# Who evicts the projection: moving the residual add from VectorE to ScalarE and GpSimd in an attention and expert kernel

## The chip, the cores and the metric

The kernel runs on one core of a Trainium2 chip. The metric is device time in microseconds (us). Engines are called by their short names: PE (TensorE), DVE (VectorE), ACT (ScalarE), POOL (GpSimd) and SP (SyncE). Each runs its own instruction list in order and waits on semaphores. DVE, ACT and POOL work from SBUF; PE writes PSUM, which DVE and ACT read and POOL does not in this kernel.

## The reference, cut to what matters

```python
# x (32,128,256), ctx (32,128,256); 16 heads of 16; 8 experts, 256 -> 1024 -> 256
q = layernorm(x) / 2;  k = ctx / 2;  v = ctx      # 16 ** -0.25 is 1/2
out = softmax(q k^T) v                       # per head
x = x + out @ w_proj.T + b_proj              # the residual the change is about
n = layernorm(x)
e = argmax(n @ Wr.T + br)                    # one expert per token
x = x + relu(n @ W1[e].T + b1[e]) @ W2[e].T + b2[e]
```

## The kernel before, in words

The 4096 tokens are 32 items of 128 rows. The program is a software pipeline written out by hand: `step(s)` runs for s = -7 to 54, and in each step every engine does the piece of every item that has the right lag. `s.has(k)` is true when item s-k exists. Lags: -6 statistics of x (DVE), -5 the root (POOL, L455), -4 the shift (POOL, L436) and the normalised queries (ACT, L512), -3 turning the queries (PE, L586, line `turn_queries`) and copying them out (ACT, L533), -2 first scores (PE, L594) and their row maximum (DVE, L1101), -1 the maximum turned (PE, L704) and added (DVE, L1086), 0 scores again with the maximum taken off (PE, L594) and the exponential (ACT, L522, called Exp(s) below), 1 the weighted values (PE, L738), their eviction (ACT, L508), the division (DVE, L1047 and L1055) and their turning (PE, L586, then ACT, L541), 2 the projection (PE, L781) and the residual add (DVE, L1018), 3 the second layernorm (POOL, L432 to L443, then ACT, L519) and its turning (PE, L586, then ACT, L537), 4 the router's logits (PE, L755) and the choice, 5 the rank of each token within its expert (PE, L748 and L749; DVE, L954), its place `spot_i` (DVE, L984), the running counts `taken` (DVE, L985) and the row written out by an indirect DMA (POOL, L467).

All scores live in one four-bank PSUM tensor, `bank_s`. So within a step the scores with the maximum off, Exp, the first scores of a later item and their row maximum follow each other: each needs the tensor that the one before leaves.

From step 16 on PE also runs one tile of 128 tokens of one expert per step (36 tiles; L602 and L612 for whole tiles, L624 and L640 for tiles of two experts), fed by rows that SP reads back (L350) and by DVE's L1072 and L1080; POOL writes each finished tile by an indirect DMA (L447). From step 13 DVE picks the tile's expert (L966, L981, L991, L1002, L1011, L1021 to L1043). Steps 5 to 15 thus have attention and routing and no expert matmuls, steps 16 to 32 have both, and later steps have tiles only.

What sets the order around the change:

- `xr_sb` (two buffers) holds x again for the residual. SP loads it at L376 after waiting for `x2_done` of the item two before; POOL adds the projection's bias to it at L461.
- ACT's order in a step before: L508, L512, L519 (x2n), L522 (Exp), the first four relus of a tile, L533 (q_t), L537, L541, the rest.
- PE's order in a step before: L738, L748 and L749, L755, L594 (maximum off), L781, L586 (weighed), L704, L586 (queries), L594 (first scores), L586 (x2n; in steps up to 14 it also waits for `q_read`, the end of ACT's L533, since both turn in the same bank), L586 (division's result), then L738 of the next step. From step 15 the queries are turned in the projection's bank and wait for `x2_done`.
- POOL's order before: L432, L436, L442, L443, the tile's indirect DMA L447, L455, L461, the row's indirect DMA L467.

```python
dve.tensor_tensor(r2[:, 0:D], bank_m[:, 0:D], xr_sb[b2_ % 2][:, :], ALU.add).then_inc(x2_done, 1)   # L1018
```

Of the kernel before, what the change touches and what calls it, by code (L numbers as in the profile page):

```python
# [17 lines left out]
P = 128  # L18
# [109 lines left out]
def build(nc, x, ctx_rows, ctx_heads, w_proj_t, b_proj, wr_t, b_r, w1_rows, w2_chunks, b1_cols, b2, consts, out):  # L128
# [4 lines left out]
    with ExitStack() as ctx:  # L133
# [58 lines left out]
        mv1, mv2 = ([sb(f"mv{n}{i}", [P, 2], F32) for i in range(2)] for n in (1, 2))  # L192
        ve1, ve2 = ([sb(f"ve{n}{i}", [P, 1], F32) for i in range(2)] for n in (1, 2))
# [57 lines left out]
        proj_done, x2_done = sem("proj_done"), sem("x2_done")  # L251
# [160 lines left out]
        def _(pool):  # L412
# [12 lines left out]
            def step(s):  # L425
                if s.number == 0:
                    prepare()
                if s.has(3):
                    b = s.item(3)
                    r = row[b % 4]  # L430
                    pool.wait_ge(stats2, CHAIN * (b + 1))
                    pool.tensor_tensor(r[:, D + 1:D + 2], ve2[b % 2][:, :], const("power"), ALU.pow).then_inc(root2, 1)  # L432
# [4 lines left out]
                if s.has(3):  # L437
                    b = s.item(3)
                    r = row[b % 4]
                    pool.wait_ge(root2, b + 1)  # L440
                    pool.wait_ge(number_set, NUMBERS if b < 4 else NUMBERS + b - 3)
                    pool.tensor_tensor(r[:, D:D + 1], r[:, D:D + 1], const("round"), ALU.add).then_inc(number_set, 1)  # L442
                    pool.tensor_scalar(r[:, D + 2:D + 3], mv2[b % 2][:, 0:1], r[:, D + 1:D + 2], -1.0, ALU.mult, ALU.mult).then_inc(shift2, 1)  # L443
                if s.has_tile(2):
                    i = s.tile(2)
                    pool.wait_ge(y_read, 2 * (i + 1))
                    pool.indirect_dma_start(  # L447
                        out=out_rows, out_offset=bass.IndirectOffsetOnAxis(ap=t_id[i % 2][:, 0:1], axis=0),
                        in_=t_out[i % 2][:, :], in_offset=None, bounds_check=TOK - 1, oob_is_err=False).then_inc(t_done[i % 2], 16)
                if s.has(-5):  # L450
                    b = s.item(-5)
                    pool.wait_ge(stats1, CHAIN * (b + 1))
                    if b >= 2:
                        pool.wait_ge(norm1, b - 1)
                    pool.tensor_tensor(rs1[b % 2][:, :], ve1[b % 2][:, :], const("power"), ALU.pow).then_inc(root1, 1)  # L455
                if s.has(1):
                    b = s.item(1)
                    if b == 0:
                        pool.wait_ge(consts_in, CONSTS_IN)
                    pool.wait_ge(xr_in[b % 2], 16 * (b // 2 + 1))  # L460
                    pool.tensor_tensor(xr_sb[b % 2][:, :], xr_sb[b % 2][:, :], b_proj_sb[:, :], ALU.add).then_inc(xr_ready, 1)  # L461
                if s.has(5):
                    b = s.item(5)
                    pool.wait_ge(number_set, NUMBERS + b + 1)
                    pool.wait_ge(shift2, b + 1)
                    pool.wait_ge(place_done, b + 1)
                    pool.indirect_dma_start(  # L467
                        out=routed, out_offset=bass.IndirectOffsetOnAxis(ap=spot_i[b % 4][:, 0:1], axis=0),
                        in_=row[b % 4][:, :], in_offset=None).then_inc(row_out[b % 4], 16)
            for n in range(FIRST, LAST + 1):  # L470
                step(Step(n))
# [7 lines left out]
        def _(act):  # L479
# [25 lines left out]
            def step(s):  # L505
# [3 lines left out]
                if s.has(-4):  # L509
# [4 lines left out]
                                   ACT.Identity, bias=nm1[b % 2][:, 0:1], scale=rs1[b % 2][:, 0:1]).then_inc(norm1, 1)  # L514
                if s.has(3):
# [56 lines left out]
        def _(pe):  # L572
# [133 lines left out]
            def turn_queries(s):  # L706
# [15 lines left out]
            def step(s):  # L722
# [18 lines left out]
                if s.has(5):  # L741
# [30 lines left out]
                if s.has(2):  # L772
# [48 lines left out]
                if s.has(3):  # L821
# [5 lines left out]
                    else:  # L827
# [3 lines left out]
                        elif s.has(2):  # L831
                            pe.wait_ge(x2_done, s.item(2) + 1)
# [28 lines left out]
        def _(dve):  # L861
# [77 lines left out]
            def step(s):  # L939
                if s.number == 1:  # L940
                    prepare()
                n1, n2, n4, n5, nw = (s.has(lag) for lag in (1, 2, 4, 5, -6))
                b1_, b2_, b4, b5, bw = (s.item(lag) for lag in (1, 2, 4, 5, -6))
# [38 lines left out]
                if n5:  # L982
                    dve.wait_ge(place, b5 + 1)
                    dve.tensor_scalar(spot_i[b5 % 4][:, :], spot_f[:, :], float(E // 2 * REGION), None, ALU.add).then_inc(place_done, 1)  # L984
                    dve.tensor_tensor(taken[:, :], taken[:, :], h5, ALU.add).then_inc(taken_done, 1)  # L985
# [20 lines left out]
                if n4:  # L1006
                    dve.wait_ge(choice, 3 * b4 + 3)
                    dve.tensor_scalar(hot[b4 % 2][:, :], const("expert"), top_f[:, 0:1], None, ALU.is_equal).then_inc(hot_done, 1)
                if pk:
                    dve.wait_ge(pick, pn + 4)  # L1010
                    dve.tensor_scalar(chosen[0:1, :], const("expert")[0:1, :], most_f[0:1, 0:1], None, ALU.is_equal).then_inc(pick, 1)  # L1011
                if n2:
                    r2 = row[b2_ % 4]
                    dve.wait_ge(proj_done, b2_ + 1)
                    dve.wait_ge(xr_ready, b2_ + 1)
                    if b2_ >= 4:
                        dve.wait_ge(row_out[b2_ % 4], 16 * (b2_ // 4))
                    dve.tensor_tensor(r2[:, 0:D], bank_m[:, 0:D], xr_sb[b2_ % 2][:, :], ALU.add).then_inc(x2_done, 1)  # L1018
# [5 lines left out]
                if n2:  # L1024
                    dve.wait_ge(x2_done, b2_ + 1)
                    if b2_ >= 1:
                        dve.wait_ge(stats2, CHAIN * b2_)
                    dve.bn_stats(st2[:, :], r2[:, 0:D]).then_inc(stats2, 1)
# [7 lines left out]
                if n2:  # L1036
                    dve.wait_ge(stats2, CHAIN * b2_ + 1)
                    if b2_ >= 2:
                        dve.wait_ge(shift2, b2_ - 1)
                    dve.bn_aggr(mv2[b2_ % 2][:, :], st2[:, :]).then_inc(stats2, 1)  # L1040
# [124 lines left out]
```

## Time and profile before

| | |
|---|---|
| median of 3 runs | 526.3 us (526.05 to 527.54) |
| profiled execution's own time | 527.34 us |
| its span | 524.9 us |
| PE, DVE, ACT, POOL busy | 496.9, 321.5, 276.7, 150.5 us |
| mean granted TensorE clock | 0.987 of full |
| DMA | 93.38 MB, mean 178 GB/s |

The span is from the first to the last instruction of the trace; the own time of the execution has some 2.4 us around it. Busy times of different engines overlap, so none of them is a part of a sum. The step time, from one Exp to the next on ACT, is the ruler used here: it is 6.92 us in steps 5 to 13 and 13.8 us in most steps from 17 to 29.

### The profile page before, as it was taken

Reading aid. Unit: us, or ns where it says so; the run is one execution under the profiler, and the core shown is the slowest. Engines: PE = TensorE matmul, PEld = TensorE weight load, DVE = VectorE, ACT = ScalarE, POOL = GpSimd, SP = SyncE. Lnnn points to the kernel's source line nnn. Section 1 sums busy time; section 2 is a strip of 40 time slices with the busy share of each in tenths; the row PEclk is TensorE's granted clock in tenths of the full one; section 3 lists DMA queues with packets and bytes.
Section 4 is the critical chain, followed back from the end, with each engine's and each line's share of the span. In section 5 each row is a group of like instructions: output and inputs, shape, how many; then the busy total and the mean of one; then the engine's idle time right before and its main releaser. Section 6 shows DMA issues by size and latency. Waiting matters only on the chain. (4 is left out here: it accounts for less than half of the span.)

```text
span 524.9 us, 16730 instructions
## 1 busy us (share of the span) xinstructions
PE 496.9 (95%) x5807; PEld 402.7 (77%) x5807; DVE 321.5 (61%) x1518; ACT 276.7 (53%) x660; POOL 150.5 (29%) x274
## 2 busy tenths in 40 slices
PE   8679999998999999999999999999999899999992
PEld 8567777786888888888888888898999855555451
DVE  6668888897755566555555555444446658777420
ACT  3456667774654444554555444444333437675761
POOL 3323555534323333323332222223221101010111
PEclk9899999998999999999999999999999999999997
DMA  6565666758644464657444435436788634544200
GB/s 195 163 190 179 203 190 206 249 179 317 205 133 142 149 235 145 235 163 243 155 154 155 153 134 214 134 122 216 279 286 280 214 130 160 174 147 182 102 4 0
DMA packets 38480, 93.38 MB, mean 178 GB/s; under 512 B 5757, under 2 KB 24448, under 8 KB 32640
## 3 DMA queue, kind: packets, MB, share of 16 engines
q1 hardware_dynamic: 34848, 83.40, 47.9%
q0 software_dynamic: 3264, 8.66, 4.4%
q8 instruction: 48, 0.79, 0.6%
q10 hardware_dynamic: 288, 0.28, 0.2%
q14 instruction: 32, 0.26, 0.1%
HBM read 82.40 MB, written 10.43 MB: 177 GB/s over the span
## 5 line engine op out<-in xcount | busy, mean ns | idle before, releaser
L612 PE MATMUL second<-w_sb,hid 128*128 x400 | 96.4, 384 | 1.0 <-issue 1.0
L447 POOL DMA_INDIRECT out<-t_out,t_id x36 | 36.7, 1020 | 183.7 <-DVE t_id L1094 183.7
L594 PE MATMUL scores<-w_all 32*128 32x128 f32 x2048 | 76.8, 287 | 9.9 <-DVE w_all L1101 5.5
L489 ACT ACTIVATE hid<-hidden,b_now 128x128 f32<-128x128 f32 x164 | 46.7, 368 | 71.6 <-PE hidden L602 71.6
L594 PEld LDWEIGHTS scores<-w_all 32*128 32x128 f32 x2048 | 64.9, 190 | 23.8 <-issue 16.3
L522 ACT ACTIVATE p_t<-scores 128x2048 f32<-128x2048 f32 x32 | 60.1, 1877 | 38.7 <-PE scores L594 38.7
L602 PE MATMUL hidden<-t_nt,w_now 128*128 128x128 f32 x656 | 79.9, 275 | 0.0
L612 PEld LDWEIGHTS second<-w_sb,hid 128*128 128x128 f32 x400 | 72.1, 190 | 9.6 <-issue 1.9
L1101 DVE TENSOR_REDUCE w_all<-scores 128x16 f32<-128x2048 f32 x32 | 73.2, 2286 | 7.5 <-PE scores L594 6.8
L602 PEld LDWEIGHTS hidden<-t_nt,w_now 128*128 128x128 f32 x656 | 77.1, 192 | 0.4
L461 POOL TENSOR_TENSOR w_all<-w_all,b_proj_sb 128x256 f32<-128x256 f32 x32 | 23.2, 725 | 87.6 <-DMA w_all<-in_x 87.6
L1018 DVE TENSOR_TENSOR w_all<-mixed,w_all 128x256 f32<-128x256 f32 x32 | 13.6, 425 | 52.2 <-PE mixed L781 52.2
L640 PE MATMUL second<-w_sb,hid 128*64 x176 | 39.8, 379 | 0.8 <-ACT hid L497 0.8
L640 PE MATMUL second<-w_now,hid 128*64 128x256 f32 x176 | 39.8, 379 | 0.0
L467 POOL DMA_INDIRECT routed<-w_all,spot_i x32 | 33.0, 1033 | 21.7 <-DVE spot_i L984 16.2
L640 PEld LDWEIGHTS second<-w_sb,hid 128*64 128x64 f32 x176 | 24.0, 137 | 17.6 <-issue 6.8
L781 PE MATMUL mixed<-w_proj_sb,w_all 128*128 128x256 f32 x128 | 36.7, 410 | 0.0
L432 POOL TENSOR_TENSOR w_all<-ve,cst 128x1 f32<-128x1 f32 x32 | 18.1, 565 | 60.5 <-DVE ve L1050 60.4
L738 PE MATMUL weighed<-p_t,w_all 128*17 128x128 f32 x1024 | 35.0, 278 | 0.0
L502 ACT ACTIVATE w_now<-w_sb 128x1024 f32 x22 | 23.2, 1055 | 18.0 <-PE second L640 18.0
L497 ACT ACTIVATE hid<-scores,b_more 128x64 f32<-128x64 f32 x88 | 32.5, 373 | 0.0
L497 ACT ACTIVATE hid<-scores,b_now 128x64 f32<-128x64 f32 x88 | 31.9, 364 | 0.0
(137 smaller groups left out, 926.2 us busy)
## 6 DMA issues: line engine op xcount, KB each, us to landing
w_now<-in_w_rows SPq DMA_DIRECT2D x36, 1024.0 KB, 5.6
w_all<-in_x SPq DMA_DIRECT2D x64, 128.0 KB, 3.1
w_all<-in_ctx_heads SPq DMA_DIRECT2D x32, 256.0 KB, 3.2
w_sb<-in_w_chunks SPq DMA_DIRECT2D x16, 512.0 KB, 5.0
w_all<-in_w_rows SPq DMA_DIRECT2D x8, 1024.0 KB, 8.4
w_all<-in_ctx_rows SPq DMA_DIRECT2D x32, 136.0 KB, 3.1
t_in<-routed SPq DMA_DIRECT2D x25, 136.0 KB, 2.2
t_in<-routed SPq DMA_DIRECT2D x22, 68.0 KB, 2.1
```

The lines of the kernel that those rows point to most:

```text
L447: pool.indirect_dma_start(out=out_rows, out_offset=bass.IndirectOffsetOnAxis(ap=t_id[i % 2][:, 0:1], axis=0), in_=t_out[i % 2][:, :], in_o ...
L467: pool.indirect_dma_start(out=routed, out_offset=bass.IndirectOffsetOnAxis(ap=spot_i[b % 4][:, 0:1], axis=0), in_=row[b % 4][:, :], in_off ...
L489: act.activation(hid[i % 2][:, n, :], src[:, c, :], ACT.Relu, bias=b1_now[i % 2][:, n:n + 1]).then_inc(hid_read, 1)
L497: act.activation(hid[i % 2][:, n, band(j)], bank_s[:, 4 + n, band(j)], ACT.Relu, bias=b1[i % 2][:, n:n + 1]).then_inc(mixed_read, 1)
L522: act.activation(p_t[:, :, :], bank_s[:, :, :], ACT.Exp, scale=SCALE).then_inc(exp_done, 1)
L594: last = pe.matmul(bank_s[:, PER * j + g, :], left[rows, g, :], right[rows, g, :], start=True, stop=True)
L602: last = pe.matmul(bank[:, c, :], w1_now[i % 3][:, k, f:f + P], t_nt[i % 2][:, k, :], start=(k == 0), stop=(k == KC - 1))
L612: last = pe.matmul(bank_y[:, 0:D], hid[i % 2][:, n, :], w2, start=(n == 0), stop=(n == FC - 1))
L640: last = pe.matmul(bank_y[band(j), 0:D], hid[i % 2][:, n, band(j)], w2, start=(n == 0), stop=(n == FC - 1))
L738: last = pe.matmul(bank_v[32 * j:32 * j + DH + 1, P * g:P * g + P], v_one[b % 2][:, h, :], p_t[:, h, :], start=True, stop=True)
L781: last = pe.matmul(bank_m[:, 0:D], o_t[:, c, :], w_proj_sb[:, c, :], start=(c == 0), stop=(c == KC - 1))
L1101: dve.tensor_reduce(smax[:, :, DH:DH + PER], bank_s[:, :, :].rearrange("p (j g) s -> p j g s", j=GROUPS), AX.X, ALU.max).then_inc(row_max, 1)
```

## The change

The residual add is taken from DVE. ACT copies the projection from PSUM into a new SBUF buffer `proj_sb` (one buffer), and POOL adds it to `xr_sb`. `spot_i` and `taken` move from DVE to POOL. The statistics of the residual (`bn_stats`, `bn_aggr`, the epsilon add) move from DVE's step of lag 2 to its step of lag 3, ahead of the division. POOL's order and ACT's order in a step change: POOL now does L436's shift, `spot_i`, `taken`, the row's indirect DMA, the tile's indirect DMA, the bias add, the second layernorm's three operations, the root of lag -5, and the residual add last; ACT does x2n after Exp and the copy of the projection behind it. PE's waits on `x2_done` become waits on `proj_read`, the end of ACT's copy.

```diff
 # POOL, in the new order (L436's shift stands ahead of all this)
+                if s.has(5):
+                    b = s.item(5)
+                    pool.wait_ge(place, b + 1)
+                    pool.tensor_scalar(spot_i[b % 4][:, :], spot_f[:, :], float(E // 2 * REGION), None, ALU.add).then_inc(place_done, 1)
+                    pool.tensor_tensor(taken[:, :], taken[:, :], hot[b % 2][:, :], ALU.add).then_inc(taken_done, 1)
                 if s.has(5):
...
                     pool.indirect_dma_start(
                         out=routed, out_offset=bass.IndirectOffsetOnAxis(ap=spot_i[b % 4][:, 0:1], axis=0),
                         in_=row[b % 4][:, :], in_offset=None).then_inc(row_out[b % 4], 16)
+                if s.has_tile(2):
...
+                if s.has(1):
...
+                    pool.tensor_tensor(xr_sb[b % 2][:, :], xr_sb[b % 2][:, :], b_proj_sb[:, :], ALU.add).then_inc(xr_ready, 1)
+                if s.has(3):
...
+                    pool.wait_ge(stats2, CHAIN * (b + 1))
+                    pool.tensor_tensor(r[:, D + 1:D + 2], ve2[b % 2][:, :], const("power"), ALU.pow).then_inc(root2, 1)
+                    pool.wait_ge(root2, b + 1)
+                    pool.wait_ge(number_set, NUMBERS if b < 4 else NUMBERS + b - 3)
+                    pool.tensor_tensor(r[:, D:D + 1], r[:, D:D + 1], const("round"), ALU.add).then_inc(number_set, 1)
+                    pool.tensor_scalar(r[:, D + 2:D + 3], mv2[b % 2][:, 0:1], r[:, D + 1:D + 2], -1.0, ALU.mult, ALU.mult).then_inc(shift2, 1)
+                if s.has(-5):
...
+                    pool.tensor_tensor(rs1[b % 2][:, :], ve1[b % 2][:, :], const("power"), ALU.pow).then_inc(root1, 1)
+                if s.has(2):
+                    b = s.item(2)
+                    pool.wait_ge(xr_ready, b + 1)
+                    pool.wait_ge(proj_read, b + 1)
+                    if b >= 4:
+                        pool.wait_ge(row_out[b % 4], 16 * (b // 4))
+                    pool.tensor_tensor(row[b % 4][:, 0:D], proj_sb[:, :], xr_sb[b % 2][:, :], ALU.add).then_inc(x2_done, 1)
 # ACT
+                if s.has(0):
+                    act.wait_ge(shifted_done, s.item(0) + 1)
+                    act.activation(p_t[:, :, :], bank_s[:, :, :], ACT.Exp, scale=SCALE).then_inc(exp_done, 1)
                 if s.has(3):
                     b = s.item(3)
                     r = row[b % 4]
                     act.wait_ge(shift2, b + 1)
                     act.activation(x2n[:, :], r[:, 0:D], ACT.Identity, bias=r[:, D + 2:D + 3], scale=r[:, D + 1:D + 2]).then_inc(norm2, 1)
-                if s.has(0):
-                    act.wait_ge(shifted_done, s.item(0) + 1)
-                    act.activation(p_t[:, :, :], bank_s[:, :, :], ACT.Exp, scale=SCALE).then_inc(exp_done, 1)
+                if s.has(2):
+                    b = s.item(2)
+                    act.wait_ge(proj_done, b + 1)
+                    if b >= 1:
+                        act.wait_ge(x2_done, b)
+                    act.activation(proj_sb[:, :], bank_m[:, 0:D], ACT.Copy).then_inc(proj_read, 1)
 # PE: turning in the projection's bank (in two places)
-                    pe.wait_ge(x2_done, s.item(2) + 1)
+                    pe.wait_ge(proj_read, s.item(2) + 1)
 # PE: before the rank matmuls, and before the projection
+                    if b >= 1:
+                        pe.wait_ge(taken_done, b)
...
+                    if b >= 1:
+                        pe.wait_ge(proj_read, b)
 # PE: before the final count
+                    if s.has_full(-PICK_AHEAD):
+                        pe.wait_ge(pick, PICK * s.tile(-PICK_AHEAD) + 2)
 # DVE
-                    dve.tensor_scalar(spot_i[b5 % 4][:, :], spot_f[:, :], float(E // 2 * REGION), None, ALU.add).then_inc(place_done, 1)
-                    dve.tensor_tensor(taken[:, :], taken[:, :], h5, ALU.add).then_inc(taken_done, 1)
...
+                    if b4 >= 2:
+                        dve.wait_ge(taken_done, b4 - 1)
                     dve.tensor_scalar(hot[b4 % 2][:, :], const("expert"), top_f[:, 0:1], None, ALU.is_equal).then_inc(hot_done, 1)
+                if n3:
+                    dve.wait_ge(x2_done, b3 + 1)
...
+                    dve.bn_stats(st2[:, :], row[b3 % 4][:, 0:D]).then_inc(stats2, 1)
...
+                    dve.bn_aggr(mv2[b3 % 2][:, :], st2[:, :]).then_inc(stats2, 1)
...
+                    dve.tensor_scalar(ve2[b3 % 2][:, :], mv2[b3 % 2][:, 1:2], EPS, None, ALU.add).then_inc(stats2, 1)
-                    dve.tensor_tensor(r2[:, 0:D], bank_m[:, 0:D], xr_sb[b2_ % 2][:, :], ALU.add).then_inc(x2_done, 1)
```

## Rows read from the trace of the kernel before

**Rows 1.** Windows (us; busy us by engine with instruction counts; clock, DMA share, GB/s).
```profile
60.00:90.00 30.00, 29.12 (x512) 23.92 (x515) 24.96 (x91) 21.37 (x30) 15.10 (x30) 1.00 0.65 197
...
145.00:300.00 155.00, 155.00 (x1903) 135.89 (x1896) 90.69 (x433) 78.80 (x176) 49.64 (x86) 1.00 0.52 173
```

**Rows 2.** Timeline, Exp of steps 11 and 12 (start, length, engine, line).
```profile
94.23 1.88 ACT L522 ACTIVATE p_t<-scores 128x2048 f32<-128x2048 f32 x1 [0.38 <-PE scores L594]
...
101.14 1.88 ACT L522 ACTIVATE p_t<-scores 128x2048 f32<-128x2048 f32 x1 [0.38 <-PE scores L594]
```

**Rows 3.** Timeline, PE and DVE between these two.
```profile
96.16 1.17 PE L594 MATMUL scores<-w_all 32*128 32x128 f32 x32
...
97.26 0.44 PE L586 MATMUL second<-cst,w_all 128*128 128x128 f32 x2
...
99.12 0.59 PE L755 MATMUL mixed<-wr_sb,w_all 128*128 128x8 f32 x4
...
99.84 0.08 DVE L954 DVE_READ_ACCUMULATOR2_ANT spot_f<- 128x1 f32 x1
...
99.92 1.17 PE L594 MATMUL scores<-w_all 32*128 32x128 f32 x32 [0.20 <-DVE w_all L1101]
```

**Rows 4.** Timeline, ACT between these two.
```profile
96.25 0.60 ACT L533 ACTIVATE w_all<-second 128x512 f32<-128x512 f32 x1
...
97.74 0.38 ACT L537 ACTIVATE w_all<-second 128x256 f32<-128x256 f32 x1 [0.89 <-PE second L586]
...
99.69 0.59 ACT L512 ACTIVATE w_all<-w_all,nm,rs 128x256 f32<-128x256 f32 x1
...
100.18 0.59 ACT L519 ACTIVATE w_all<-w_all 128x256 f32<-128x256 f32 x1
```

**Rows 5.** Timeline, POOL, DVE and SP of steps 11 and 12.
```profile
93.28 0.73 POOL L461 TENSOR_TENSOR w_all<-w_all,b_proj_sb 128x256 f32<-128x256 f32 x1 [1.83 <-DMA w_all<-in_x]
...
93.45 0.57 DVE L985 TENSOR_TENSOR taken<-taken,hot 128x8 bf16<-128x8 bf16 x1
...
94.36 1.06 POOL L467 DMA_INDIRECT routed<-w_all,spot_i  x1 [0.36 <-issue]
...
95.72 0.33 SPq L376 DMA_DIRECT2D w_all<-in_x  x1
...
96.65 0.57 POOL L432 TENSOR_TENSOR w_all<-ve,cst 128x1 f32<-128x1 f32 x1 [1.23 <-DVE ve L1050]
...
97.61 0.25 POOL L443 TENSOR_SCALAR w_all<-mv,w_all 128x1 f32<-128x1 f32 x1
```

**Rows 6.** Timeline, POOL of step 14.
```profile
117.41 1.06 POOL L467 DMA_INDIRECT routed<-w_all,spot_i  x1 [0.16 <-issue]
118.51 0.58 POOL L432 TENSOR_TENSOR w_all<-ve,cst 128x1 f32<-128x1 f32 x1
```

**Rows 7.** The line L376, its transfers' landing times.
```profile
DMA to landing us min/median/max: 2.2/3.2/5.1
```

**Rows 8.** Timeline, Exp of steps 14, 15 and 16, and PE between them.
```profile
115.17 1.88 ACT L522 ACTIVATE p_t<-scores 128x2048 f32<-128x2048 f32 x1 [0.38 <-PE scores L594]
...
119.74 0.41 PE L586 MATMUL hidden<-cst,w_all 128*128 128x128 f32 x2 [1.09 <-DVE w_all L1086]
...
121.94 2.09 PE L594 MATMUL scores<-w_all 32*128 32x128 f32 x32 [0.20 <-DVE w_all L1101]
...
124.06 1.88 ACT L522 ACTIVATE p_t<-scores 128x2048 f32<-128x2048 f32 x1 [1.28 <-PE scores L594]
...
133.02 1.88 ACT L522 ACTIVATE p_t<-scores 128x2048 f32<-128x2048 f32 x1 [0.16 <-PE scores L594]
```

**Rows 9.** Windows, the stretch of the slower clock.
```profile
122.00:125.00 3.00, 3.00 (x35) 2.60 (x36) 1.49 (x17) 1.72 (x3) 0.43 (x1) 0.50 0.99 316
```

**Rows 10.** Timeline, ACT and PE of step 18.
```profile
162.52 0.60 PE L586 MATMUL mixed<-cst,w_all 128*128 128x128 f32 x4
...
162.80 1.14 ACT L489 ACTIVATE hid<-hidden,b_now 128x128 f32<-128x128 f32 x4 [1.46 <-PE hidden L602]
```

More of the change, by code:

```diff
@@ L192, in build @@
         mv1, mv2 = ([sb(f"mv{n}{i}", [P, 2], F32) for i in range(2)] for n in (1, 2))
+        proj_sb = sb("proj_sb", [P, D], F32)
         ve1, ve2 = ([sb(f"ve{n}{i}", [P, 1], F32) for i in range(2)] for n in (1, 2))
@@ L250, in build @@
         recip_done, o_done, o_turned, o_read = sem("recip_done"), sem("o_done"), sem("o_turned"), sem("o_read")
-        proj_done, x2_done = sem("proj_done"), sem("x2_done")
+        proj_done, proj_read, x2_done = sem("proj_done"), sem("proj_read"), sem("x2_done")
         stats2, root2, shift2, norm2 = sem("stats2"), sem("root2"), sem("shift2"), sem("norm2")
@@ L427, in step @@
                     prepare()
[L428 to L432, printed above, removed]
                 if s.has(-4):
@@ L436, in step @@
                     pool.tensor_scalar(nm1[b % 2][:, :], mv1[b % 2][:, 0:1], rs1[b % 2][:, 0:1], -1.0, ALU.mult, ALU.mult).then_inc(shift1, 1)
[L437 to L461, printed above, removed]
+                if s.has(5):
[3 more added lines that the diff above has]
+                    pool.tensor_tensor(taken[:, :], taken[:, :], hot[b % 2][:, :], ALU.add).then_inc(taken_done, 1)
                 if s.has(5):
@@ L469, in step @@
                         in_=row[b % 4][:, :], in_offset=None).then_inc(row_out[b % 4], 16)
+                if s.has_tile(2):
+                    i = s.tile(2)
+                    pool.wait_ge(y_read, 2 * (i + 1))
+                    pool.indirect_dma_start(
+                        out=out_rows, out_offset=bass.IndirectOffsetOnAxis(ap=t_id[i % 2][:, 0:1], axis=0),
+                        in_=t_out[i % 2][:, :], in_offset=None, bounds_check=TOK - 1, oob_is_err=False).then_inc(t_done[i % 2], 16)
+                if s.has(1):
+                    b = s.item(1)
+                    if b == 0:
+                        pool.wait_ge(consts_in, CONSTS_IN)
+                    pool.wait_ge(xr_in[b % 2], 16 * (b // 2 + 1))
+                    pool.tensor_tensor(xr_sb[b % 2][:, :], xr_sb[b % 2][:, :], b_proj_sb[:, :], ALU.add).then_inc(xr_ready, 1)
+                if s.has(3):
+                    b = s.item(3)
+                    r = row[b % 4]
+                    pool.wait_ge(stats2, CHAIN * (b + 1))
[5 more added lines that the diff above has]
+                if s.has(-5):
+                    b = s.item(-5)
+                    pool.wait_ge(stats1, CHAIN * (b + 1))
+                    if b >= 2:
+                        pool.wait_ge(norm1, b - 1)
+                    pool.tensor_tensor(rs1[b % 2][:, :], ve1[b % 2][:, :], const("power"), ALU.pow).then_inc(root1, 1)
[6 more added lines that the diff above has]
+                    pool.tensor_tensor(row[b % 4][:, 0:D], proj_sb[:, :], xr_sb[b % 2][:, :], ALU.add).then_inc(x2_done, 1)
             for n in range(FIRST, LAST + 1):
@@ L831, in step @@
                         elif s.has(2):
-                            pe.wait_ge(x2_done, s.item(2) + 1)
+                            pe.wait_ge(proj_read, s.item(2) + 1)
                         else:
@@ L941, in step @@
                     prepare()
-                n1, n2, n4, n5, nw = (s.has(lag) for lag in (1, 2, 4, 5, -6))
-                b1_, b2_, b4, b5, bw = (s.item(lag) for lag in (1, 2, 4, 5, -6))
+                n1, n3, n4, n5, nw = (s.has(lag) for lag in (1, 3, 4, 5, -6))
+                b1_, b3, b4, b5, bw = (s.item(lag) for lag in (1, 3, 4, 5, -6))
                 pk, i = s.has_full(-PICK_AHEAD), s.tile(-PICK_AHEAD)
@@ L1023, in step @@
                     dve.tensor_scalar(spare_f[0:1, :], most[0:1, 0:1], 0.0, float(SPARE), ALU.is_le, ALU.mult).then_inc(pick, 1)
[L1024 to L1028, printed above, removed]
                 if pk:
@@ L1035, in step @@
                     dve.tensor_copy(tile_expert[0:1, i:i + 1], most_f[0:1, :]).then_inc(picked, 1)
[L1036 to L1040, printed above, removed]
                 if pk:
```

17 lines of the change are left out of this document (6 added, 11 removed).

## The prediction

> **What bounds the kernel now.** I read the windows first. PE is busy 29.12 of 30 us in the steps of attention alone, and 155.00 of 155.00 us in the steps that also run an expert tile [rows 1]. So from step 17 to 32 nothing can be won; only a new wait can cost. Then I read the timeline of steps 5 to 13. From one Exp to the next are 101.14 - 94.23 = 6.91 us [rows 2]. Within it Exp (1.88) is followed by the first scores at 96.16, these by the row maximum, this by the next scores at 99.92, which waited 0.20 us for the maximum [rows 3], these by Exp: a loop through the one score tensor. PE has those 0.20 us to spare and hardly more, so the step has two near limits, the score loop and PE's own list. Last, the steps at the seam: PE waits 1.09 us for DVE's L1086 in step 14, then its clock is at the lower of its levels, 1.2 GHz, around 122 to 125 us, and its scores take 2.09 us in place of 1.17 [rows 3, 8, 9]. Step 15 repeats the wait (8.96 us to the next Exp, the one before 8.89).
>
> **The change, part by part.** I follow the step of type 5 to 13, with 0 at the end of the logits on PE (99.12 + 0.59 = 99.71) [rows 3].
>
> DVE. It loses the add behind the projection, `spot_i` and `taken` (0.57 us here [rows 5]); the statistics keep their number and come earlier, from a residual that was ready a step ago. DVE is then early for everything; in a step of type 5 to 13 that is worth at most the 0.20 us, since the score loop stays.
>
> POOL. This is where I expect the loss. Before, the row's indirect DMA and the bias add came last in POOL's step, and the second layernorm's three operations came first, for an x2n that ACT did late. Now ACT does x2n directly behind Exp, ahead of q_t; PE's turning of x2n waits for q_t; and what x2n waits for (`shift2`) stands in POOL behind `spot_i`, `taken`, the row DMA and the bias add, which all wait for the rank of this same step. The chain, in us after the logits' end:
> - DVE's accumulator read ends at 99.84 + 0.08, so 0.21 [rows 3]; POOL starts 0.07 later, 0.28 (a wake: PE's scores end at 101.09 and Exp starts at 101.14, 0.05 [rows 2, 3]; I take 0.05 to 0.1).
> - `spot_i` and `taken` on POOL: no row shows them. The nearest is L443, 0.25 for 128x1, and the smallest they could cost is not much under it; the far end is the power, 0.57 [rows 5]. I take 0.20 each, since an add of one constant does less than L443: 0.68.
> - POOL's idle ahead of the row DMA: 0.36 in this step, 0.16 in step 14 [rows 5, 6]. I take 0.40, since in the same steps it follows an operation on whose end it waits: 1.08.
> - The row DMA occupies POOL from start to next start 118.51 - 117.41 = 1.10 [rows 6]: 2.18.
> - Bias add 0.73 [rows 5], its data landed by then (below): 2.91. Power 0.57: 3.48; the number's add, not over L443's 0.25, taken as 0.16: 3.64; L443 0.25: 3.89; ACT wakes at 3.96.
>
> Exp ends at 101.14 + 1.88 - 99.71 = 3.31, so ACT now stands idle 0.65 us. Then x2n, 100.18 - 99.69 = 0.49 to the next start; the projection's copy, of L537's shape (0.38), 0.28 to the next start (the overlap of 0.10 as between L512 and L519); q_t 0.60 [rows 4]: 5.33. PE starts x2n's turning at 5.38; from there to the logits' end it took 99.71 - 97.26 = 2.45 [rows 3]. The new step is 7.83 us in place of 6.92: +0.91. In it PE would wait about 0.8 us for q_t.
>
> Here the Trainium skill bears: Perfetto Trace Analysis, section GPSIMD Engine Instruction, says that a GpSimd span in a profile is unreliable and should be timed from start to next start. The row DMA's span is 1.06 and its start-to-start 1.10, so by either the sum is the same within 0.04 here; had the next operation started far earlier than the span's end, the chain would have been shorter.
>
> How many steps: the chain needs lag 5, so it sets the intervals from Exp(5) to Exp(14), nine, 9 x 0.91 = 8.2. Steps 3 and 4 have x2n and the copy ahead of q_t but no row DMA: +0.1 each, 0.2. At the seam the same chain takes the place of the wait for L1086: the interval 14 to 15 becomes 7.8 for 8.89, -1.1, and 15 to 16, with a tile's turning of 0.3 in it, 8.1 for 8.96, -0.8 [rows 8].
>
> Steps 17 to 31, 15 of them. `proj_read` must be there when PE turns the queries at 162.52; Exp ended at 162.80 - 1.46 = 161.34 [rows 10]. x2n and the copy end 0.49 + 0.38 = 0.87 later, 162.21, if `shift2` is in time, and both fit in ACT's idle 1.46. POOL has a second indirect DMA ahead of the bias add there; by the same terms `shift2` comes near Exp's end, so 0.3 us of cover. If it is gone each tenth costs 15 x 0.1 = 1.5. I put 0.7 down for the few steps where the bias add's data comes late.
>
> The loads of x for the residual (L376) now start after POOL's add: ACT's copy ends at 4.45 + 0.38 = 4.83, POOL adds until 5.6, SP issues at 5.7. With 3.2 us to landing the data is there at 8.9, or 1.1 in the next step, under the 2.18 at which POOL wants it; with the longest, 5.1, at 3.0, which would add 0.8 [rows 7]. The transfers of k and v just ahead of it are long done by then, so I leave it at nothing.
>
> The rule of the Trainium skill that speaks against the change is the lock of the shared port pair (SBUF — State Buffer, section SBUF: two separate sides): a VectorE instruction with two SBUF inputs and a GpSimd one that reads SBUF shut each other out for the whole instruction. The trace agrees: `taken` took 0.57 us beside POOL's L461 and ended with it [rows 5]. With 32 more adds of 0.73 us on POOL it could hold DVE up to 0.7 us in a step, 0 in this sum because DVE's list is early.
>
> Sum: 8.2 + 0.2 - 1.1 - 0.8 + 0.7 = +7.2. Against the profiled execution: span 524.9 + 7.2 = 532.1, own time 527.34 + 7.2 = 534.5. That execution is 1.04 over the median of 526.3, so I forecast 533.5.
>
> The ends of the unknowns: with 0.16 us ahead of the row DMA and wakes of 0.05 the step is 7.5, and the sum 9 x 0.6 + 0.2 - 1.4 - 1.2 = +3.0, or 529.3. With both small operations at 0.57 and 0.2 more ahead of the DMA the step is 8.8, and the sum 9 x 1.9 + 0.2 + 0 + 0.2 + 1.5 = +19, or 545; I hold this end for unlikely, as only the power shows such a price.
>
> **The rivals.**
> - Faster: POOL's chain is hidden under Exp. It decides at 3.31: the chain (3.96) must be 0.65 shorter. For it: POOL is busy only half of the stretch [rows 1], and the row DMA might let the next operation in sooner when that is not a power. Against it: the 1.10 from start to start [rows 6]. Then the step is 7.0, limited by ACT's x2n and copy ahead of q_t (9 x 0.1), and DVE's earlier L1086 takes away the seam's waits, 8.89 to 7.0 and 8.96 to 7.3 [rows 8]: 0.9 + 0.2 - 1.9 - 1.7 = -2.5, or 523.8.
> - No difference: the chain is late by half, step 7.3: 9 x 0.4 + 0.2 - 1.6 - 1.4 = +0.8, or 527.
> - Slower still: PE's clock. PE's wait of some 0.8 us now comes in every step, and after 1.09 in one it went to 1.2 GHz, after the same wait a step later not [rows 8, 9]. A fall costs at least 2.09 - 1.17 = 0.92 on the scores alone. With one in every second step, five or six more: 533.5 + 5 = 538.5.
>
> **How the numbers follow.** My forecast (529 to 537) 0.54; clock falls 0.18; no difference 0.15; faster 0.13. Under 0.3% (1.6 us) no change can be told: faster is below 524.7, slower above 527.9. Slower 0.72, same 0.15, faster 0.13. The range runs from 526 to 541; it leaves out the faster case and the far end of the small operations' price.
>
> **What would show it.** Right: Exp to Exp near 7.8 us in steps 5 to 13; ACT's x2n waiting for POOL behind each of these Exps; PE's turning of x2n waiting for q_t; no wait for L1086 in steps 14 and 15; steps of 13.8 unchanged. Wrong: x2n directly behind Exp, or a step of 6.9 to 7.1. POOL's start-to-start from `spot_i` to the bias add tells which term was off (1.9 forecast).

## The result: slower, and by three times the forecast

The kernel before took 526.9 us (median of 6 runs, 525.8 to 528.6), the changed one 548.8 us (6 runs, 545.8 to 552.0). The ratio is 1.042, 95% interval 1.039 to 1.045. The forecast was 533.5 us with a range of 526 to 541, so the direction was right and the size was not. The profiled execution took 549.23 us, its span is 547.4; before, the span was 524.9. The sum below explains these 22.5 us of span.

The start of Exp in each step marks the steps, as in [rows 2]. All times are us of the two profiled executions:

| stretch | before | after | difference | forecast |
|---|---|---|---|---|
| start of the span to Exp(1) | 25.11 | 27.56 | +2.45 | 0 |
| Exp(1) to Exp(5) | 27.60 | 27.54 | -0.06 | +0.2 |
| Exp(5) to Exp(14), 9 intervals | 62.46 | 72.31 | +9.85 | +8.2 |
| Exp(14) to Exp(15) | 8.89 | 11.87 | +2.98 | -1.1 |
| Exp(15) to Exp(16) | 8.96 | 8.67 | -0.29 | -0.8 |
| Exp(16) to Exp(18) | 26.45 | 26.86 | +0.41 | 0 |
| Exp(18) to Exp(29), 11 intervals | 151.79 | 157.93 | +6.14 | +0.7 |
| Exp(29) to Exp(31) | 26.32 | 26.32 | 0 | 0 |
| Exp(31) to the end | 187.32 | 188.34 | +1.02 | 0 |

The waits of the changed kernel, longest totals of PE and two of ACT and POOL (engine, line waited for: us in total, times, longest):

```profile
PE second L602 <- ACT w_all L549: 17.7, 12, 3.1
PE mixed L602 <- ACT proj_sb L538: 5.6, 13, 0.8
...
ACT w_all L532 <- POOL w_all L466: 39.9, 30, 5.7
...
POOL routed L443 <- issue: 21.1, 32, 0.8
POOL w_all L457 <- DMA w_all<-in_x: 19.4, 5, 6.2
```

PE has two new waits: 12 times for the copy of the queries (L549), 13 times for the copy of the projection (L538). Both copies stand behind ACT's x2n (L532), and that waits for `shift2` of POOL's L466 in 30 of 32 steps. The row `POOL routed L443 <- issue` is the one to remember: 32 times POOL stands idle some 0.65 us ahead of the row's DMA, and no releaser is named.

The timeline of the changed kernel: a step of attention alone (it answers to [rows 2 to 5]), the seam (to [rows 8]) and a step with a tile (to [rows 10]):

```profile
101.64 0.59 PE L773 MATMUL mixed<-wr_sb,w_all 128*128 128x8 f32 x4
...
102.53 0.24 POOL L436 TENSOR_SCALAR spot_i<-spot_f 128x1 uint32<-128x1 f32 x1 [2.05 <-DVE spot_f L976]
102.74 0.19 POOL L437 TENSOR_TENSOR taken<-taken,hot 128x8 bf16<-128x8 bf16 x1
103.59 1.08 POOL L443 DMA_INDIRECT routed<-w_all,spot_i  x1 [0.65 <-issue]
104.70 0.74 POOL L457 TENSOR_TENSOR w_all<-w_all,b_proj_sb 128x256 f32<-128x256 f32 x1
105.39 0.59 POOL L462 TENSOR_TENSOR w_all<-ve,cst 128x1 f32<-128x1 f32 x1
106.06 0.19 POOL L465 TENSOR_TENSOR w_all<-w_all,cst 128x1 f32<-128x1 f32 x1
106.22 0.27 POOL L466 TENSOR_SCALAR w_all<-mv,w_all 128x1 f32<-128x1 f32 x1
...
106.52 0.60 ACT L532 ACTIVATE w_all<-w_all 128x256 f32<-128x256 f32 x1 [1.23 <-POOL w_all L466]
...
107.29 0.59 ACT L549 ACTIVATE w_all<-second 128x512 f32<-128x512 f32 x1
...
108.02 0.41 PE L602 MATMUL second<-cst,w_all 128*128 128x128 f32 x2 [1.51 <-ACT w_all L549]
...
109.64 0.59 PE L773 MATMUL mixed<-wr_sb,w_all 128*128 128x8 f32 x4
...
124.89 0.65 SPq L377 DMA_DIRECT2D w_all<-in_x  x1
...
130.32 0.72 POOL L457 TENSOR_TENSOR w_all<-w_all,b_proj_sb 128x256 f32<-128x256 f32 x1 [1.62 <-DMA w_all<-in_x]
...
133.62 0.41 PE L602 MATMUL second<-cst,w_all 128*128 128x128 f32 x2 [3.10 <-ACT w_all L549]
...
137.12 2.09 PE L610 MATMUL scores<-w_all 32*128 32x128 f32 x32
...
186.44 0.24 POOL L436 TENSOR_SCALAR spot_i<-spot_f 128x1 uint32<-128x1 f32 x1 [6.92 <-DVE spot_f L976]
...
187.49 1.10 POOL L443 DMA_INDIRECT routed<-w_all,spot_i  x1 [0.65 <-issue]
188.89 1.00 POOL L449 DMA_INDIRECT out<-t_out,t_id  x1 [0.30 <-issue]
...
189.16 1.88 ACT L527 ACTIVATE p_t<-scores 128x2048 f32<-128x2048 f32 x1 [2.40 <-PE scores L610]
...
191.43 0.27 POOL L466 TENSOR_SCALAR w_all<-mv,w_all 128x1 f32<-128x1 f32 x1
...
191.74 0.60 ACT L532 ACTIVATE w_all<-w_all 128x256 f32<-128x256 f32 x1 [0.70 <-POOL w_all L466]
...
192.75 0.63 PE L602 MATMUL mixed<-cst,w_all 128*128 128x128 f32 x4 [0.37 <-ACT proj_sb L538]
```

Read the first part from the logits to the logits: 109.64 - 101.64 = 8.00 us, the new step. The chain is the one of the forecast, link by link, POOL to ACT to PE. In the seam the load of x lands late, POOL's bias add waits 1.62 us for it, and PE 3.10 us in place of the 1.51 us of the steps before; then PE's scores take 2.09 us. In the steps with a tile two indirect DMAs stand between `spot_i` and `shift2`, and x2n starts 0.70 us after ACT was free. The forecast had named steps of 13.8 us unchanged as a sign of being right; they are 14.36 us.

A window shows the clock of the seam (busy us by engine with counts; clock, DMA share, GB/s), as [rows 9] did for the kernel before:

```profile
134.00:140.80 6.80, 6.80 (x77) 5.36 (x76) 3.44 (x26) 3.30 (x5) 2.71 (x6) 0.50 0.88 282
```

PE was at 1.2 GHz for 6.8 us right behind its wait of 3.10 us; before, the stretch at that level in the seam was half as long, 122.0 to 125.4. Both kernels have a second such stretch near 20 us, and the changed one a third, from 7.7 to 11.1.

### The profile page after: what moved, and what is told of

The parts are those of the page before. It is cut to its first block and busy times, and to the rows that moved or that the text cites. A ratio compares the mean times of both kernels' runs of the same rounds, so it can differ in the third digit from the quotient of the medians.

```text
span 547.4 us, 16850 instructions
## 1 busy us (share of the span) xinstructions
PE 498.9 (91%) x5807; PEld 404.2 (74%) x5807; DVE 327.7 (60%) x1422; ACT 284.1 (52%) x692; POOL 190.2 (35%) x370
## 5 line engine op out<-in xcount | busy, mean ns | idle before, releaser
L436 POOL TENSOR_SCALAR spot_i<-spot_f 128x1 uint32<-128x1 f32 x32 | 7.6, 236 | 147.9 <-DVE spot_f L976 147.9
L443 POOL DMA_INDIRECT routed<-w_all,spot_i x32 | 35.1, 1097 | 21.1 <-issue 21.1
L976 DVE CUSTOM_DVE_ANT_0 spot_x<-mixed,hot 128x8 f32<-128x8 f32 x32 | 5.3, 166 | 59.7 <-PE mixed L773 58.1
L532 ACT ACTIVATE w_all<-w_all 128x256 f32<-128x256 f32 x32 | 19.2, 599 | 39.9 <-POOL w_all L466 39.9
L602 PE MATMUL second<-cst,w_all 128*128 128x128 f32 x96 | 16.3, 283 | 18.1 <-ACT w_all L549 17.7
```

What stands on the lines that cost most here:

```text
L443: pool.indirect_dma_start(out=routed, out_offset=bass.IndirectOffsetOnAxis(ap=spot_i[b % 4][:, 0:1], axis=0), in_=row[b % 4][:, :], in_off ...
```

## The experiments

Theory P: the added time is POOL's chain `spot_i` to `shift2` and nothing else; each operation taken off it gives its price back. The rivals are written with each run. The kernel before was run again beside each group of experiments, and each ratio is to those runs: 525.9 us for the first four, 526.6 for the next three, 526.3 for the last two. Kernels are named by what they do; "the changed kernel" is what each edit starts from, except where another is named.

**Both indirect DMAs last in POOL's step.**

```
POOL's step, changed kernel: nm | spot_i, taken | row DMA | tile DMA | bias add | layernorm 2 | rs1 | residual add
here:                        nm | spot_i, taken | bias add | layernorm 2 | rs1 | residual add | row DMA | tile DMA
```

> The changed kernel with POOL's two indirect DMAs moved to the end of its step, behind the residual add; all else as changed. Theory P (POOL's list sets the step): the 0.65 + 1.11 us of the row DMA leave the chain in steps 5 to 13, and 0.30 + 1.0 more leave it in steps 18 to 28, so the step goes from 8.00 to 7.0-7.2 and from 14.36 to 13.80, and the seam interval 14 to 15 from 11.9 to 8-9. Total 525 to 530 us. Rival A (ACT's two operations ahead of q_t cost the step by themselves): steps of 5 to 13 stay at or over 7.6, steps 18 to 28 at 14.1 or more; total over 538 us. Rival X (the late load of x for the residual sets it): steps 5 to 13 at 7.6 to 8 with POOL's bias add waiting for the DMA; total over 535 us.

Measured: 531.8 us (528.1 to 534.2), ratio to the kernel before 1.009 (1.007 to 1.012). It is 5.9 us over the kernel before, where the changed kernel was 21.9 over: 16 us are back by order alone. That falls short of the 525 to 530 of Theory P, while the times of both rivals, 535 or more, are out. Intervals of steps 5 to 13 are 7.05 to 7.48 us, those of 18 to 28 13.79 to 13.82. This profile also has no fall of the clock at the seam. What is left is the wait of the second rival, which the DMAs had hidden, as the timeline of this kernel shows:

```profile
119.94 0.73 POOL L443 TENSOR_TENSOR w_all<-w_all,b_proj_sb 128x256 f32<-128x256 f32 x1 [2.43 <-DMA w_all<-in_x]
...
121.72 0.60 ACT L532 ACTIVATE w_all<-w_all 128x256 f32<-128x256 f32 x1 [1.87 <-POOL w_all L452]
...
123.22 0.41 PE L602 MATMUL second<-cst,w_all 128*128 128x128 f32 x2 [2.15 <-ACT w_all L549]
```

The bias add now waits for the load of x in 22 steps, 36.7 us in all (5 times and 19.4 us in the changed kernel). Its wait is passed on to ACT and PE, since `shift2` is queued behind it.

**Only the tile's DMA last.**

```
here: nm | spot_i, taken | row DMA | bias add | layernorm 2 | rs1 | residual add | tile DMA
```

> The changed kernel with only the tile's indirect DMA (absent before step 18) moved to the end of POOL's step. Theory P: steps 5 to 13 stay at 8.00, steps 18 to 28 go from 14.36 back to 13.80, so 6 to 7 us less than the changed kernel, 542 us. Rival A (ACT's copy ahead of PE's turning of the queries is what costs 0.55 in steps 18 to 28): no difference to 548.8 us. If the row DMA's own gap and length suffice to make it late there, steps of 14.1 would be seen.

Measured: 540.1 us (539.7 to 541.6), ratio 1.025 (1.022 to 1.029), 8.7 us under the changed kernel (6 to 7 were forecast). Intervals 6 to 13 stay at 8.00, those of 18 to 28 fall from 14.36 to 13.79. Its timeline in a step with a tile:

```profile
187.94 1.88 ACT L527 ACTIVATE p_t<-scores 128x2048 f32<-128x2048 f32 x1 [2.40 <-PE scores L610]
...
188.89 0.27 POOL L460 TENSOR_SCALAR w_all<-mv,w_all 128x1 f32<-128x1 f32 x1
...
189.71 0.59 ACT L532 ACTIVATE w_all<-w_all 128x256 f32<-128x256 f32 x1
```

`shift2` ends at 189.16, 0.66 us before Exp does (189.82), and x2n waits for nothing. So the row's DMA makes the steps with attention alone longer, and the tile's DMA, together with it, those with a tile.

**One more power ahead of the row's DMA**, its result used by nothing.

```
+ pool.tensor_tensor(idle_f[:, b:b + 1], const("round"), const("power"), ALU.pow)   # behind taken
```

> The changed kernel with one idle power of 128x1 on POOL between the running counts and the row DMA, once per step with a row (its result is not used). Theory P: each of the nine intervals of steps 5 to 13 grows by its 0.57 us, to 8.57, and steps 18 to 28 to 14.9; 21 x 0.57 = 12 us more, 560 to 562 us. If POOL's list has slack in one of the two stretches, that stretch does not grow (5 or 7 us more in all); if in both, no difference. If the idle of 0.65 us before the row DMA is time POOL spends ahead of it anyway, the power may be hidden in it and nothing grows.

Measured: 548.9 us (546.7 to 549.1), ratio 1.041 (1.037 to 1.045): no more than the changed kernel. From interval 8 on the steps grew by 0.05 us, not by 0.56. The timeline of this kernel says why:

```profile
110.61 0.24 POOL L437 TENSOR_SCALAR spot_i<-spot_f 128x1 uint32<-128x1 f32 x1 [2.05 <-DVE spot_f L978]
110.82 0.19 POOL L438 TENSOR_TENSOR taken<-taken,hot 128x8 bf16<-128x8 bf16 x1
110.98 0.56 POOL L439 TENSOR_TENSOR idle_f<-cst 128x1 f32<-128x1 f32 x1
111.73 1.09 POOL L445 DMA_INDIRECT routed<-w_all,spot_i  x1 [0.19 <-issue]
```

The power went into the idle time ahead of the DMA, which shrank from 0.65 to 0.19. So most of this idle is no price of POOL's queue: the DMA starts 111.73 - 110.85 = 0.88 us after `spot_i` is written though POOL works meanwhile. In the changed kernel, where it does not, it is 103.59 - 102.77 = 0.82. Over all 32 row DMAs the shortest such distance is 0.81 in the kernel before and 0.80 in the changed one (30 of the 32 there lie between 0.81 and 0.83). The kernel before had shown it all along, in a row that the forecast didn't read (its timeline; it belongs beside [rows 5]):

```profile
93.40 0.14 DVE L984 TENSOR_SCALAR spot_i<-spot_f 128x1 uint32<-128x1 f32 x1
```

94.36 - 93.54 = 0.82. The 0.36 and 0.16 us of idle in [rows 5, 6] were the rest of that distance, behind a bias add that had covered part of it.

**Places and running counts back on DVE**, the rest as changed.

```
- pool.tensor_scalar(spot_i[b % 4][:, :], spot_f[:, :], float(E // 2 * REGION), None, ALU.add)
- pool.tensor_tensor(taken[:, :], taken[:, :], hot[b % 2][:, :], ALU.add)
+ dve.tensor_scalar(spot_i[b5 % 4][:, :], spot_f[:, :], float(E // 2 * REGION), None, ALU.add)
+ dve.tensor_tensor(taken[:, :], taken[:, :], h5, ALU.add)
```

> The changed kernel with spot_i and taken back on DVE, where they were. Theory P: the row DMA then waits for DVE's spot_i, which comes as late as POOL's, so the step stays at 7.8 to 8.0 and the total within 3 us of 548.8. If the two small operations and the wait on them (0.24 + 0.19 + the 0.65 of idle) are the part that was mis-sized, the step falls to 7.3 to 7.6 and the total to 541 to 544 us.

Measured: 554.2 us (553.0 to 556.2), ratio 1.052 (1.048 to 1.056), 5 us over the changed kernel; neither of the two times forecast came. The distance holds with another writer (its timeline):

```profile
105.45 0.13 DVE L1001 TENSOR_SCALAR spot_i<-spot_f 128x1 uint32<-128x1 f32 x1
...
106.41 1.06 POOL L438 DMA_INDIRECT routed<-w_all,spot_i  x1 [3.31 <-DVE spot_i L1001]
```

106.41 - 105.58 = 0.83. From the end of DVE's accumulator read (105.05) to the row DMA it is 1.36 us here and 103.59 - 102.44 = 1.15 in the changed kernel, as DVE comes to `spot_i` only 0.40 us after that read, behind other work. The steps with a tile grew too, to 14.65 us in most. The clock falls to 1.2 GHz at 76.7 and 110.9 as well, where the changed kernel has no fall. Moving the places to POOL was, given the rest of the change, a gain.

**The kernel before with the places and counts on POOL**, and nothing else of the change.

```
  (POOL, ahead of the row DMA, last in its step)
+ pool.tensor_scalar(spot_i[b % 4][:, :], spot_f[:, :], float(E // 2 * REGION), None, ALU.add)
+ pool.tensor_tensor(taken[:, :], taken[:, :], hot[b % 2][:, :], ALU.add)
```

> The kernel before with only spot_i and taken moved to POOL, right ahead of the row DMA, which still comes last in POOL's step; PE's and DVE's new waits on the counts with them. Theory P: nothing late stands behind the row DMA, so steps 5 to 13 stay at 6.9 and steps 18 to 28 at 13.8; total within 1 us of before, at best 1 us under it through DVE's 0.3 us of relief in steps 14 and 15. Rival: the ranks' new wait on POOL's counts holds PE, steps over 7.0 and the total 2 us or more over before.

Measured: 525.8 us (524.7 to 528.7) beside 526.6, ratio 0.998 (0.997 to 1.000): no difference that can be told. The idle ahead of the row DMA is 0.65 to 0.67 us in 31 of 32 steps here also (0.82 in one), and costs nothing: steps 5 to 12 stay at 6.92, since nothing that the step needs is queued behind it.

**Layernorm and residual add first, then the bias add, DMAs last.** The loads of x no longer stand ahead of `shift2`.

```
here: nm | spot_i, taken | layernorm 2 | rs1 | residual add | bias add | row DMA | tile DMA
```

> The kernel with both indirect DMAs last (first experiment) and in addition POOL's bias add moved from ahead of the second layernorm's three operations to behind the residual add, so that x2n no longer waits for the load of x. Theory: the irregular steps (7.2 to 7.5 in steps 8 to 13, 8.64 and 9.21 at the seam), where POOL waited up to 2.4 us for that load ahead of ACT's x2n, go: steps 5 to 13 all at 7.05, the seam at 7.5 to 8 and 8 to 8.5; total 2 to 3 us under the 531.8 of the first experiment. Rival: the load is only late because DMA engines are loaded and the wait moves to the residual add or to the next step, then no difference.

Measured: 531.2 us (529.1 to 533.3), ratio 1.009 (1.006 to 1.012). That is the rival's outcome, no difference to the first experiment's 531.8. Intervals to step 11 are 6.84 to 7.15 (one of 7.37), but 12 to 13 is 8.99, 13 to 14 8.55. The timeline of this kernel shows a wait of another kind:

```profile
108.14 0.72 POOL L459 TENSOR_TENSOR w_all<-proj_sb,w_all 128x256 f32<-128x256 f32 x1 [2.81 <-DMA routed<-w_all,spot_i]
...
110.86 0.27 POOL L432 TENSOR_SCALAR nm<-mv,rs 128x1 f32<-128x1 f32 x1
...
111.17 0.60 ACT L522 ACTIVATE w_all<-w_all,nm,rs 128x256 f32<-128x256 f32 x1 [2.52 <-POOL nm L432]
...
113.58 1.17 PE L610 MATMUL scores<-w_all 32*128 32x128 f32 x32 [1.86 <-ACT p_t L527]
```

The residual add writes one of four row buffers, and the DMA that last read this buffer had been issued only a step earlier, last in POOL's list. These DMAs took up to 7.8 us to land (median 3.1); this one was issued at 100.53, beside one load of 1 MB and one of 0.5 MB. The add waits 2.81 us, the next number of the statistic (L432) comes late behind it and the row DMA, and so do the normalised queries (L522) and Exp. The interval behind, 13 to 14, has the clock at 1.2 GHz from some 115 to 119 us.

**The same with ACT's copy of the projection behind its copy of the queries** in the steps up to 14.

```
- (ahead of the queries' copy)  act.activation(proj_sb[:, :], bank_m[:, 0:D], ACT.Copy)
+ (behind it, steps to 14)      act.activation(proj_sb[:, :], bank_m[:, 0:D], ACT.Copy)
```

> As the one with the bias add behind, and in steps up to 14 ACT's copy of the projection behind q_t in place of ahead of it. Theory A' (the last 0.13 us of the step are the copy, and x2n, ahead of q_t): 9 steps go from 7.05 to 6.92, another 1.2 us less, 526 to 528 us in all, equal to before within a few tenths or under it through the seam. Rival: 7.05 stays, as x2n's 0.49 alone is enough, or the residual add then comes too late for the load of x.

Measured: 531.0 us (529.4 to 533.1), ratio 1.009 (1.006 to 1.012), no better. The early steps are 6.84 us, from 6 on 7.04 (one 7.37), and 12 to 13 and 13 to 14 take 9.23 and 9.43: here the residual add waits 3.21 us for a row's DMA, and the clock is at 1.2 GHz from some 115 to 122 us. Taking the copy's 0.26 us off the path to PE bought nothing while POOL's L432 stood behind the row DMA: in its timeline ACT's L522 waits for that, not for the copy.

```profile
57.59 1.20 POOL L471 DMA_INDIRECT routed<-w_all,spot_i  x1 [0.18 <-issue]
58.84 0.28 POOL L432 TENSOR_SCALAR nm<-mv,rs 128x1 f32<-128x1 f32 x1
...
59.15 0.60 ACT L522 ACTIVATE w_all<-w_all,nm,rs 128x256 f32<-128x256 f32 x1 [1.14 <-POOL nm L432]
```

**Layernorm first, the row's DMA right behind it**, with the copies as changed.

```
here: nm | spot_i, taken | layernorm 2 | row DMA | rs1 | residual add | bias add | tile DMA
```

> Same operations as the changed kernel; only POOL's order is another: number of the statistic, places, layernorm chain, row DMA, second shift, residual sum of the second layer, bias add, tile DMA. Theory P (what stands on the chain after the projection's logits sets steps 5 to 13; the row DMA left the step too late when it stood behind the bias add, so the residual add of the next step waited 2.81 us for it): with the row DMA some 3 us earlier that wait goes. Steps 5 to 13 at 7.0 to 7.05 us each, with none of the 9 us steps at 12 and 13; the interval 14 to 15 at 7.2 to 8; steps 18 to 28 at 13.8. Total 525 to 528 us. Rival R (the large load of weights that lands during steps 12 and 13 delays POOL's or DVE's transfers wherever they stand): an interval of more than 8 us remains at 12 or 13 and the total is 529 to 532. Rival S (a row DMA in the middle of the order costs its fixed lag on POOL and moves it to the second layer's residual sum): steps 7.4 or more, total 532 and above.

Measured: 528.1 us (526.3 to 529.2), ratio 1.003 (1.001 to 1.005). It is the changed kernel's work in another order, and 1.8 us over the kernel before in place of 21.9. Steps 5 to 13 take 6.94 to 7.06 (two 7.37), the long ones at 12 and 13 are gone, 14 to 15 is 7.21, 15 to 16 8.81, and the clock has no fall at the seam. In no step does the residual add wait for a row's DMA now. Rivals R and S fall; the time is at the upper end of the 525 to 528 forecast.

**The same with the copy behind the queries.**

> As the kernel with the layernorm chain first, and ACT's copy of the projection behind its copy of the queries in steps up to 14. Theory P: the copy (0.36 us) leaves the chain, steps 5 to 13 at 6.84 to 6.95 us, total 524 to 527 us, within 1.5 us of the kernel with the layernorm chain first alone, less by up to 1. Rival R: a step above 8 us remains at 12 or 13 and the total is 529 or more. Rival S: steps 7.3 or more.

Measured: 524.0 us (522.5 to 525.5) beside 526.3, ratio 0.994 (0.992 to 0.997). This beats the kernel before by 0.6%. It is 4.1 us under the last one, where 1 at most was forecast; the two profiled executions lie only 2.0 apart (steps 5 to 13 are 2.2 shorter, the seam 0.4 longer), and the rest is not explained. Its timeline of one step:

```profile
93.97 1.88 ACT L527 ACTIVATE p_t<-scores 128x2048 f32<-128x2048 f32 x1 [0.57 <-PE scores L616]
...
95.65 0.27 POOL L446 TENSOR_SCALAR w_all<-mv,w_all 128x1 f32<-128x1 f32 x1
95.95 0.60 ACT L532 ACTIVATE w_all<-w_all 128x256 f32<-128x256 f32 x1
96.24 1.09 POOL L452 DMA_INDIRECT routed<-w_all,spot_i  x1 [0.32 <-issue]
...
99.31 0.26 POOL L432 TENSOR_SCALAR nm<-mv,rs 128x1 f32<-128x1 f32 x1
99.60 0.60 ACT L522 ACTIVATE w_all<-w_all,nm,rs 128x256 f32<-128x256 f32 x1
...
100.81 1.88 ACT L527 ACTIVATE p_t<-scores 128x2048 f32<-128x2048 f32 x1 [0.60 <-PE scores L616]
```

`shift2` ends at 95.92 and Exp at 95.85: ACT goes straight on. The statistic's number (L432) is ready at 99.57, just as the normalised queries (L522) start at 99.60. From Exp to Exp it is 6.84 us, 0.08 less than before, in eleven of the intervals to 13; the intervals 14 to 15 and 15 to 16 sum to 16.45 us in place of 17.85. These are 0.9 + 1.4 us, and 16 to 17 gives 0.26 back. The seam's part can't be put down to the removed wait for DVE's L1086 [rows 8] alone: the kernel before ran there at 1.2 GHz from 122.0 to 125.4, its scores taking 2.09 and its projection 1.83 us, and this profile has no fall there, with 1.17 and 1.13. That alone is 1.62 us. Whether the wait that is gone also kept the clock up is argued, not shown. The interval 15 to 16 still has PE waiting 1.59 us, now for ACT's copy of the projection, which in step 15 stands ahead of the queries' copy again.

## Why the prediction was wrong

- **Views and bounds of the kernel before**: as read. PE had 0.2 us to spare in the steps of attention, and a new wait of 1.51 us there made the step 1.08 us longer.
- **The chain**: the right one, and in the right order. PE's turning of x2n waits for L549, and ACT's x2n for POOL, as forecast. Term by term, in us after the logits' end (102.23 in the changed kernel): `spot_i` starts at 0.30 (forecast 0.28); row DMA 1.36 (1.08); bias add 2.47 (2.18), so 1.11 for the DMA as read; power 3.16 (2.91); number 3.83 (3.48); x2n 4.29 (3.96); PE 5.79 (5.38); next logits' end 8.00 (7.83). PE's wait for q_t is 1.51 us, where about 0.8 was forecast.
- **The step that failed first: "POOL's idle ahead of the row DMA, I take 0.40".** It is 0.65 in this place, since the DMA starts 0.81 to 0.83 us after the end of the operation that writes its indices. The two small operations cost 0.41 together, as forecast, but only `spot_i` counts, since the distance starts at its end (0.30 + 0.24 + 0.82 = 1.36); `taken` hides inside it. Idle time of an engine had been read as a property of the engine, while it was the rest of a distance from another instruction. The power costs 0.67 from start to start and not 0.57, a second and smaller miss. PE's part came 0.24 shorter (2.21 for 2.45) and hid most of both. The stretch came to +9.85 for +8.2; this error alone would have left the time in the range.
- **The step that failed most: "by the same terms `shift2` comes near Exp's end", and with it "I put 0.7 down" for steps 17 to 31.** Steps 18 to 28 alone measured 6.14. The forecast's terms from `spot_i` to `shift2` with a second indirect DMA are 0.80 + 1.10 + 1.10 + 0.73 + 0.57 + 0.16 + 0.25 = 4.71 us, a sum it did not write down. The timeline of the kernel before, two rows of which stand below, leaves 161.35 - 156.72 = 4.63 for it, from 0.07 behind the accumulator's read (156.57 + 0.08) to Exp's end (159.47 + 1.88). So by these terms `shift2` comes 0.1 late, and the 0.3 of cover on PE's side (162.52 - 162.21) hides that.

```profile
156.57 0.08 DVE L954 DVE_READ_ACCUMULATOR2_ANT spot_f<- 128x1 f32 x1
...
159.47 1.88 ACT L522 ACTIVATE p_t<-scores 128x2048 f32<-128x2048 f32 x1 [1.92 <-PE scores L594]
```

The room was as forecast, 4.60 in the changed kernel (186.44 to 191.04); the chain was not. It took 5.26 (191.70 - 186.44): 0.25 more ahead of the first DMA, 0.30 of idle ahead of the second, which starts 1.40 us after the first and not 1.10, and 0.13 more behind the power, less 0.15 on the second DMA and the bias add. x2n is 0.70 us late. The cover was half as large as forecast, since PE starts 0.15 us after the copy's end (192.60 to 192.75), for which nothing had been put down: 0.70 - 0.16 = 0.54, and the interval is 0.56 longer, 11 times. PE's timeline shows 0.37 of it as a wait for the copy; the other 0.17 is the overlap with which PE's queries (L586) had started ahead of the shown end of the tile's matmuls before. That the tile's DMA is what decides is shown: put last, the 0.56 are gone.
- **The seam: "7.8 for 8.89" became 11.87.** The forecast left the loads of x "at nothing" and named 0.8 for the longest landing. The load was issued 6.65 us after the logits' end of step 13 (forecast 5.7) and the bias add started 5.43 us behind that, having stood 1.62 us, and with it `shift2`, x2n, q_t and PE. Then PE was at 1.2 GHz for 6.8 us: weighed, logits and scores took 1.91, 1.00 and 2.09 us in place of 1.07, 0.59 and 1.17, 2.2 us more. 8.00 + (3.10 - 1.51) + 2.17 = 11.8. The rival of the clock had the right mechanism, in the place with the longest wait. Where a fall comes is not settled: eight waits of 1.51 or 1.52 us in the steps before the seam brought none in this trace, and one of 1.78 us ahead of them (ending at 59.99) brought none either, while the experiments with the tile's DMA last and with the power have a fall at 58 us, right behind the same wait of 1.78 and 1.79 us.
- **The start: +2.45 us before Exp(1)** has nothing to do with POOL's order. In this profile the second load of x landed 1.1 us later and the clock was at 1.2 GHz from 7.7 to 11.1. The same work gave Exp(1) at 25.6 and 25.7 in the profiles with the tile's DMA last and with the power, and at 27.6 with the places on DVE. The kernel with the power had a fall at 58 us that this one lacks, which is why the totals are alike nonetheless.
- **Behind Exp(31): +1.02**, in which POOL's order plays no part that was found; it isn't explained.
- **DVE's side**: early, as forecast: PE's waits for L1086, 1.09 us each in steps 14 and 15 before, are gone. It shows in no total of the changed kernel, since POOL's chain is later. In one place DVE ran long beside POOL's bias add: the operation of L1045 took 0.75 us (139.68 to 140.43), where it took 0.15 at 188.61, and ended with POOL's L457 (139.66 to 140.39).

The same operations in other orders took from 528 to 549 us. So eviction by ACT and addition by POOL as such did not cost the 22 us; what stood between POOL's first wait of the step and `shift2` did, with what the late loads and the clock added to it. Where ACT's copy stands is worth 4 us at most, the difference of the last two experiments.

The Trainium skill (Perfetto Trace Analysis, section DMA Instruction — SWDGE (GPSIMD)) says that the profile ends such an instruction when the last descriptor is generated, and that it has no start marker of its own. The runs agree with the first to the point that POOL's next operation starts 0.03 us behind the shown end. The second is a reason to distrust an idle time ahead of such an instruction as much as its length. That the 0.65 us are work which POOL must do in its turn is excluded for all but 0.19, as the power ran in the rest of them; whether the distance from the index is a wait or a part of the instruction that runs beside others, no run here separates.

## What to carry to other kernels

List what an in-order engine has between the wait that opens its step and the one result that another engine waits for. Anything that can go behind that result goes there: a DMA issue, or an operation that itself waits for a load, but not so late that the buffer it frees is missed a step later. Give idle time ahead of an instruction a cause before giving it a price: measure it from each of its inputs, over all its repetitions; a distance that never falls under one value (here 0.81 us in 32 of 32) is a latency, and work of another kind fits into it (0.56 us were tried here, at 0.05 us a step). And "near the end of Exp" is a number like any other: add up both sides, the chain and the room for it, before a loss is put down as small.

## What the runs showed of the hardware

- The row's indirect DMA starts no sooner than 0.80 us after the end of the operation that wrote its indices, from DVE or from POOL; where nothing else holds it, mostly 0.81 to 0.83. Then it holds POOL for mostly 1.10 to 1.14 us, for 128 rows of about 1 KB.
- With nothing new to wait for, an indirect DMA starts 0.17 us behind a 128x256 add, 0.30 behind another indirect DMA, 0.32 behind the 128x1 operation of `shift2`; behind the added power it was 0.19.
- On POOL a 128x1 add costs 0.24 and a 128x8 add of bf16 0.19 us; the power 0.57, but 0.67 to the start of an operation that needs its result.
- An indirect write of 128 rows landed in 2.5 to 8.3 us, with medians of 2.9 to 4.8 by kernel; the 8.3 is of the changed one.
- The same wait of PE, 1.78 to 1.79 us in step 5, was followed by a fall of the granted clock from 2.4 to 1.2 GHz in two profiles and not in that of the changed kernel. At the seam the clock fell behind waits of 1.09 and 3.10 us.
